# Gated delta rule with a mixture of experts: opening in groups, triangular solve moved to POOL, shared experts moved into the last tails

### Which function is being tuned?

```python
x = x + attn(layernorm(x))            # T = 2048, DIM = 256
x = x + ffn(layernorm(x))

# attn
qkv = silu(causal_conv(x @ W_qkv.T, conv_w, taps=4))    # 2048 channels
z = x @ W_z.T
beta = sigmoid(x @ W_b.T)
g = -exp(A_log) * softplus(x @ W_a.T + dt_bias)
q, k = l2norm(q) * 64 ** -0.5, l2norm(k)                # 8 heads, each used by 2 value heads
for t in range(T):                                      # S: 16 heads x 64 x 64
    S = S * exp(g[t])
    S = S + outer(k[t], (v[t] - k[t] @ S) * beta[t])
    o[t] = q[t] @ S
y = (norm_weight * rmsnorm(o) * silu(z)) @ W_out.T

# ffn
h = rmsnorm(x) * norm_w
w, ids = top_k(softmax(h @ router_w.T), 4); w /= sum(w)
routed = sum(w * (silu(g) * u) @ w2[ids])               # g, u = split(h @ w1[ids])
shared = (silu(h @ sg) * (h @ su)) @ sd
out = x + routed + shared
```

### Which lines change?

It does five things together. The opening loads, normalizes and transposes x in groups of 2, 6 and 8 blocks, by `bn_stats` on DVE and a biased, scaled copy on ACT, and puts the first projections and the steps of the gates between them. All 31 elimination steps of the solve go from DVE to POOL. The second tap of the convolution becomes a third accumulating instruction of DVE: the second ACT copy of `mul` and the POOL addition `sum` go away. The keys are no longer scaled on POOL (`ktb`); instead DVE scales the update (`up`), and each matmul of the state update takes 128 columns, so that there are half as many. At the end the results of the first 12 blocks and the late expert weights are loaded, and up to 12 shared items are issued, among the stages of the last two tails; the last loop has a place of its own for each of the 16 blocks, stores from it, and takes up to 8 loads at a time. All stages have new planned times, with tables of their own for the last two pairs; the planned distance between pairs goes from 95.20 to 94.99.

```diff
+GROUPS = ((0, 2), (2, NB // 2), (NB // 2, NB)) if NB > 4 else ((0, 2), (2, NB))
+SOON = max(NB - 4, 1)
-PAIR = 95.20
+PAIR = 94.99
...
+    out = [("norm", 0), ("turnx", 0)] + [("proj", 0, s, i) for s in range(2) for i in range(2)]
+    for g in range(1, len(GROUPS)):
+        out += [("norm", g), ("turnx", g)]
+        if g == 1:
+            out += [("mul", 0, s, i) for s in range(2) for i in range(2)]
+    return out + [(name, 0, s) for s in range(2) for name in ("tap", "sum", "silu")] + [("gate", 0)]
...
-        if item[1] == NB - 1 and item[0] in ("x2", "xn", "rt", "ex", "tk", "rank", "slot", "send") and step < NB - 3:
+        if not before and item[0] in FILL and item[1] >= NB - 2 and step < SOON:
             out.append(("experts", step))
...
         def _(sp):
...
+            load_x(0)
+            for dst, src in ((wqkv, w_qkv), (cw, conv_w)):
+                sp.dma_start(dst, src).then_inc(s_wq, 16)
+            for g in range(1, len(GROUPS)):
+                load_x(g)
...
-                if name == "oe" and ix[0] == NC - 1:
+                if name == "late":
                     sp.wait_ge(S["au_mm"], NC)
                     sp.wait_ge(S["s_out"], NC)
+                    load_results(0, 0, SOON)
                     load_experts(1)
-                    load_results(0, 0, NB - 1)
...
             for b in range(NB):
-                wait(sp, S["fin_out"], b - 3)
-                sp.dma_start(fin4[:, b % 4, :, :], rows[b]).then_inc(s_f[b % 4], 16)
+                wait(sp, S["fin_out"], b - 7)
+                sp.dma_start(fin[:, b, :, :], rows[b]).then_inc(s_f[b % 8], 16)
...
         def _(pool):
...
-                if name == "sum":
...
-                    g.tensor_tensor(ca[:, f % 2, :, :], ca[:, f % 2, :, :], conv_to(p, s_), ALU.add).then_inc(S["sum_out"], 1)
-                if name == "ktb":
...
+                if name == "el":
+                    p, j = ix
+                    rows, cols = H - 1 - j, j + 1
+                    step = EL * p + 2 * j
+                    t = solve_tmp[:, 0:rows * cols].rearrange("p (i k) -> p i k", i=rows)
+                    if j == 0:
+                        pool.wait_ge(S["lx_out"], p + 1)
+                        wait(pool, S["te_out"], 2 * p)
+                        pool.wait_ge(S["tl_out"], 2 * p + 2)
+                    else:
+                        pool.wait_ge(S["el"], step)
+                    g.tensor_tensor(t, nl[:, j + 1:H, j:j + 1].broadcast_to([P, rows, cols]),
+                                    tl[:, j:j + 1, 0:cols].broadcast_to([P, rows, cols]), ALU.mult).then_inc(S["el"], 1)
+                    pool.wait_ge(S["el"], step + 1)
+                    g.tensor_tensor(tl[:, j + 1:H, 0:cols], tl[:, j + 1:H, 0:cols], t, ALU.add).then_inc(S["el"], 1)
...
         def _(act):
...
-            a.activation(xsq, xc.rearrange("p b d -> p (b d)"), ACT.Square).then_inc(S["xsq_out"], 1)
...
+                for b in range(*GROUPS[g]):
+                    a.activation(xall[:, b, :], xall[:, b, :], ACT.Identity, bias=small[:, 0, b:b + 1],
+                                 scale=small[:, 2, b:b + 1]).then_inc(S["xn_out"], 1)
...
-                    a.activation(conv_to(p, s_)[:, i, :], from_[:, 1:1 + W2], ACT.Copy, scale=cw[:, u, 1:2]).then_inc(S["mul_out"], 1)
...
                 if name == "ue":
                     n, = ix
-                    act.wait_ge(S["u_mm"], n + 1)
+                    act.wait_ge(S["up_out"], n + 1)
...
         def _(dve):
...
-            def eliminate(p, j):
...
-                    for k in range(2, TAPS):
+                    for k in range(1, TAPS):
...
+                if name == "up":
+                    n, = ix
+                    dve.wait_ge(S["u_mm"], n + 1)
+                    v.tensor_tensor(rr, by_head(UR), ndb[:, n, :].unsqueeze(2).broadcast_to([P, KR, DH]), ALU.mult).then_inc(S["up_out"], 1)
...
-                wait(dve, s_o[b % 2], 16 * (b // 2))
-                v.tensor_tensor(frow[:, b % 2, :], two[:, 0, :], acc[:, b, :], ALU.add).then_inc(S["fin_out"], 1)
+                v.tensor_tensor(four[:, 0, :], four[:, 0, :], acc[:, b, :], ALU.add).then_inc(S["fin_out"], 1)
...
         def _(pe):
...
                 if name == "ku":
                     n, = ix
                     pe.wait_ge(S["ue_out"], n + 1)
-                    pe.wait_ge(S["ktb_out"], n + 1)
+                    pe.wait_ge(S["up_out"], n + 1)
                     wait(pe, S["s_out"], n)
-                    for h in range(KR):
+                    for kt in range(KT):
                         for hp in range(2):
-                            ins = mm(KU[half(hp), DH * h:DH * h + DH], ktb[half(hp), h, :], us[half(hp), h, :], start=True, stop=True)
+                            ins = mm(KU[half(hp), P * kt:P * kt + P], ktok[half(hp), n // 2 % 4, n % 2, kt, :],
+                                     rr[half(hp), 2 * kt:2 * kt + 2, :].rearrange("p r d -> p (r d)"), start=True, stop=True)
```

More of the change, by code:

```diff
@@ new lines @@
+END_0 = {
+    "dload": [(-62.3, 0), (-56.7, 1), (-53.9, 2), (-51.1, 3)],
+    "proj": [(-51.6, 0, 0), (-50.5, 0, 1), (-47.2, 1, 0), (-46.2, 1, 1), (-43.5, 2, 0), (-42.4, 2, 1), (-30.1, 3, 0), (-29, 3, 1),
+          (-21.4, 4, 0), (-20.3, 4, 1), (-19.3, 5, 0), (-18.2, 5, 1), (-9, 6, 0), (-8, 6, 1), (-6.3, 7, 0), (-5.2, 7, 1)],
+    "xload": [(-50.5,)],
+    "blank": [(-50.4,)],
+    "mul": [(-49.3, 0, 0), (-48.8, 0, 1), (-43.9, 1, 0), (-42.7, 1, 1), (-41.2, 2, 0), (-40.7, 2, 1), (-27.8, 3, 0), (-27.3, 3, 1),
+          (-18.7, 4, 0), (-18.2, 4, 1), (-17, 5, 0), (-16.5, 5, 1), (-6.8, 6, 0), (-6.3, 6, 1), (-4, 7, 0), (-3.5, 7, 1)],
+    "tap": [(-48.2, 0), (-42, 1), (-36.8, 2), (-25, 3), (-15.3, 4), (-12.4, 5), (-5.4, 6), (-2.6, 7)],
+    "silu": [(-45.2, 0), (-38.8, 1), (-25.8, 2), (-22, 3), (-12.3, 4), (-9.4, 5), (-2.4, 6), (0.5, 7)],
+    "ss": [(-28, 0), (-11, 1)],
+    "ssq": [(-22.2, 0), (-7.7, 1)],
+    "rpow": [(5.8, 0), (14.5, 1)],
+    "kt": [(8.9, 0), (14.8, 1)],
+    "kn": [(10.3, 0), (16.7, 1)],
+    "nd": [(11.8, 0), (13.4, 1), (18, 2), (19, 3)],
+    "scan": [(13, 0), (14.7, 1), (19.2, 2), (20.5, 3)],
+    "kb": [(13.8, 0), (20.2, 1)],
+    "ke": [(16.4, 0), (22.8, 1)],
+    "kk": [(27.3, 0), (30.6, 1), (32.4, 2), (37.9, 3)],
+    "nt": [(30.7, 0), (33.8, 1), (36.2, 2), (39.2, 3)],
+    "lg": [(41.1,)],
+    "kqs": [(42.4, 0), (115.1, 1), (120.4, 2), (126.8, 3)],
+    "ebload": [(42.5, 0), (115.1, 1), (120.4, 2), (126.8, 3)],
[25 rows of a table added]
+    "osq": [(132.7, 0), (156.2, 1)],
+    "nin": [(135.9, 0), (157.5, 1)],
+    "npow": [(139.6, 0), (166.2, 1)],
+    "yn": [(143.2, 0), (169.8, 1)],
+    "yt": [(144.9, 0, 0), (146.7, 0, 1), (171.6, 1, 0), (173.9, 1, 1)],
+    "yg": [(145.7, 0, 0), (147.5, 0, 1), (173.1, 1, 0), (175.3, 1, 1)],
+    "op": [(148.9, 0), (177.3, 1)],
+    "x2": [(153.1, 0), (181.6, 1)],
+    "xin": [(153.2, 0), (181.7, 1)],
+    "lnp": [(154.9, 0), (197, 1)],
+    "xn": [(155.6, 0), (199.2, 1)],
+    "rmp": [(156.9, 0), (201.7, 1)],
+    "hh": [(159.3, 0), (202.5, 1)],
+    "base": [(159.4, 0), (202.5, 1)],
+    "hr": [(160.5, 0), (206.5, 1)],
+    "ht": [(161.5, 0), (210.4, 1)],
+    "htb": [(162.6, 0), (213, 1)],
+    "rt": [(163.2, 0), (214.3, 1)],
+    "mx": [(164.6, 0), (215.1, 1)],
+    "ex": [(165.3, 0), (215.9, 1)],
+    "tk": [(167.3, 0), (218.4, 1)],
+    "rank": [(170, 0), (221.1, 1)],
+    "slot": [(171.8, 0), (222, 1)],
+    "send": [(173.6, 0), (224.1, 1)],
+    "blanks": [(173.6, 0), (224.2, 1)],
+}
@@ new lines @@
+END_1 = {
+    "dload": [(-62.3, 0), (-56.7, 1), (-53.9, 2), (-51.1, 3)],
+    "proj": [(-51.6, 0, 0), (-50.5, 0, 1), (-47.2, 1, 0), (-46.2, 1, 1), (-43.5, 2, 0), (-42.4, 2, 1), (-30.1, 3, 0), (-29, 3, 1),
+          (-21.4, 4, 0), (-20.3, 4, 1), (-19.3, 5, 0), (-18.2, 5, 1), (-9, 6, 0), (-8, 6, 1), (-6.3, 7, 0), (-5.2, 7, 1)],
+    "xload": [(-50.5,)],
+    "blank": [(-50.4,)],
+    "mul": [(-49.3, 0, 0), (-48.8, 0, 1), (-43.9, 1, 0), (-42.7, 1, 1), (-41.2, 2, 0), (-40.7, 2, 1), (-27.8, 3, 0), (-27.3, 3, 1),
+          (-18.7, 4, 0), (-18.2, 4, 1), (-17, 5, 0), (-16.5, 5, 1), (-6.8, 6, 0), (-6.3, 6, 1), (-4, 7, 0), (-3.5, 7, 1)],
+    "tap": [(-48.2, 0), (-42, 1), (-36.8, 2), (-25, 3), (-15.3, 4), (-12.4, 5), (-5.4, 6), (-2.6, 7)],
+    "silu": [(-45.2, 0), (-38.8, 1), (-25.8, 2), (-22, 3), (-12.3, 4), (-9.4, 5), (-2.4, 6), (0.5, 7)],
+    "ss": [(-28, 0), (-11, 1)],
+    "ssq": [(-22.2, 0), (-7.7, 1)],
+    "rpow": [(5.8, 0), (14.5, 1)],
+    "kt": [(8.9, 0), (14.8, 1)],
+    "kn": [(10.3, 0), (16.7, 1)],
+    "nd": [(11.8, 0), (13.4, 1), (18, 2), (19, 3)],
+    "scan": [(13, 0), (14.7, 1), (19.2, 2), (20.5, 3)],
+    "kb": [(13.8, 0), (20.2, 1)],
+    "ke": [(16.4, 0), (22.8, 1)],
+    "kk": [(27.3, 0), (30.6, 1), (32.4, 2), (37.9, 3)],
+    "nt": [(30.7, 0), (33.8, 1), (36.2, 2), (39.2, 3)],
+    "lg": [(41.1,)],
+    "kqs": [(42.4, 0), (102.6, 1), (107.9, 2), (127, 3)],
+    "ebload": [(42.5, 0), (102.6, 1), (108, 2), (127, 3)],
[25 rows of a table added]
```

(206 more changed lines are left out.)

315 lines of the change are left out of this document (164 added, 151 removed), and 95 rows, old and new, of tables (CHAIN, END_0, END_1, FRONT).

### What does the profiler show before the change?

How to read it: one execution, slowest core, us unless ns; L and a number is a source line. 1 busy time by engine, 2 the same in 40 slices (tenths; PEclk the granted TensorE clock), 3 DMA queues, 4 the chain that set the end, 5 groups by cost and what they waited for, 6 DMA issues and landing times.

```text
span 1273.2 us, 32965 instructions
## 1 busy us (share of the span) xinstructions
PE 978.7 (77%) x12871; PEld 819.2 (64%) x12871; DVE 822.4 (65%) x1859; ACT 530.0 (42%) x1042; POOL 557.4 (44%) x507
## 2 busy tenths in 40 slices
PE   0685599789889879978977986886785799989940
PEld 0573577667778677767867776775674467767730
DVE  5227867877896986888689698779333343333345
ACT  1343365256355544625635453451332224434410
POOL 2034454465364555546445554543342105545530
PEclk9768689769779976977987897697697999999975
DMA  5373302055326706714640670661796814444346
GB/s 213 75 193 95 96 11 60 23 149 149 89 63 155 182 23 164 190 39 114 160 124 21 169 200 23 160 169 34 178 350 250 276 42 126 128 123 130 110 144 204
DMA packets 182359, 165.67 MB, mean 130 GB/s; under 512 B 75699, under 2 KB 174908, under 8 KB 181312
## 3 DMA queue, kind: packets, MB, share of 16 engines
q1 hardware_dynamic: 172272, 144.60, 41.3%
q0 software_dynamic: 7632, 16.87, 4.2%
q10 hardware_dynamic: 2304, 2.10, 0.5%
HBM read 66.03 MB, written 101.55 MB: 132 GB/s over the span
## 4 chain that ended last, share of the span: by engine, by line
PE 38%; DVE 33%; issue 11%; POOL 7%; DMA 7%; ACT 3%; SPq 1%; DVEq 0%; POOLq 0%; ACTq 0%
DVE arena L829 6%; DVE arena L832 6%; PE ps L1305 6%; PE ps L1093 4%; POOL nrm L503 3%; DVE arena L845 3%; PE ps L1156 3%; PE ps L1238 3%; PE ps L1102 2%; PE ps L1328 2%; DMA out<-work 2%; POOL slotted L580 2%; DVE work L920 2%; DMA work<-htd 2%; PE ps L1296 2%
## 5 line engine op out<-in xcount | busy, mean ns | idle before, releaser
L1093 PE MATMUL ps<-work,arena 128*128 128x259 f32 x512 | 164.0, 475 | 18.8 <-DVE arena L845 16.3
L531 POOL TENSOR_TENSOR arena<-arena 128x512 f32<-128x512 f32 x64 | 84.7, 1324 | 141.6 <-DVE arena L845 141.5
L1093 PEld LDWEIGHTS ps<-work,arena 128*128 128x128 f32 x512 | 116.3, 238 | 45.6 <-DVE arena L845 18.8
L591 POOL DMA_INDIRECT picked<-work x95 | 93.4, 983 | 113.0 <-DVE work L1026 64.2
L845 DVE SCALAR_TENSOR_TENSOR arena<-ps,cw,arena 128x256 f32<-128x256 f32 x256 | 107.1, 475 | 55.3 <-ACT arena L640 55.2
L1016 DVE TENSOR_TENSOR work<-work,ps 128x128 f32<-128x128 f32 (+1 forms) x111 | 34.0, 307 | 139.7 <-ACT work L746 113.2
L832 DVE TENSOR_TENSOR arena<-arena 128x31 f32<-128x31 f32 (+15 forms) x248 | 117.8, 475 | 8.5
L829 DVE TENSOR_TENSOR arena<-arena 128x31 f32<-128x31 f32 (+15 forms) x248 | 104.1, 420 | 7.5 <-POOL arena L511 1.3
L1305 PE MATMUL ps<-arena,work 128*128 x380 | 102.0, 391 | 7.1 <-issue 6.2
L646 ACT ACTIVATE arena<-arena 128x512 f32<-128x512 f32 x64 | 40.3, 629 | 157.6 <-POOL arena L531 157.6
L580 POOL DMA_INDIRECT slotted<-hr,slots x64 | 65.1, 1016 | 79.8 <-DVE slots L983 65.2
(11 more groups left out here) (223 smaller groups left out, 2328.2 us busy)
## 6 DMA issues: line engine op xcount, KB each, us to landing
slotted<-blank SPq DMA_DIRECT2D x17, 4128.0 KB, 20.1
arena<-in_w SPq DMA_DIRECT2D x2, 6528.0 KB, 18.6
work<-slotted SPq DMA_DIRECT2D x95, 129.0 KB
arena<-tab SPq DMA_DIRECT2D x64, 128.0 KB, 3.4
work<-tab SPq DMA_DIRECT2D x64, 128.0 KB, 3.3
arena<-picked SPq DMA_DIRECT2D x16, 512.0 KB, 4.8
work<-xtd SPq DMA_DIRECT2D x8, 259.0 KB, 10.5
arena<-in_x SPq DMA_DIRECT2D x1, 2048.0 KB, 8.5
```

The costliest lines, as they stand in the source:

```text
L531: g.tensor_tensor(ca[:, f % 2, :, :], ca[:, f % 2, :, :], conv_to(p, s_), ALU.add).then_inc(S["sum_out"], 1)
L591: g.indirect_dma_start(out=picked, out_offset=bass.IndirectOffsetOnAxis(ap=to, axis=0), in_=yrow[:, j % SLOTS, :], in_offset=None, bounds_ ...
L1093: ins = mm(to[:, 0:WX], wqkv[:, k, m:m + P], xt2[:, p % 3, k, :], start=k == 0, stop=k == KD - 1)
```

### How fast was the old version?

| | before |
|---|---|
| time, median of 3 runs | 1275.51 us (1269.92 to 1276.7) |
| time of the profiled execution | 1274.97 us |
| span of its profile | 1273.2 us |
| granted TensorE clock, mean | 0.839 |
| PE busy | 978.7 us (77%) |
| DVE busy | 822.4 us (65%) |
| POOL busy | 557.4 us (44%) |
| ACT busy | 530.0 us (42%) |
| chain that ended last, by engine | PE 38%, DVE 33%, issue 11%, POOL 7%, DMA 7%, ACT 3% |

### What was predicted before the run?

PE and DVE were taken to share the limit in the middle, which would move to POOL for 0 gain; opening 10 to 15, tails 20 and last loop 12 us sum to about 44 us, so 1232 us, range 1186 to 1275 us.

### What happened to the run time?

Faster: a run takes 5.6% less time than it did.

The changed kernel took 1202.46 us (median, 1201.84 to 1203.27) against 1275.4 us for the kernel before: a ratio of 0.9436, 95% interval 0.9408 to 0.9465, about 73 us less.

What follows compares the result with a forecast made beforehand.

Steps and rivals of the forecast that it cites:

- a gain counted as 0: Middle of the kernel: the distance between pairs was to stay about as it is, so 0 us.
- the limit would move from DVE to POOL: Middle, 95 us stretch: POOL rises to about 85 us, DVE falls to about 65 us, PE does nearly the same work.
- The solve's cost on POOL: Middle: solve estimated at 46 us of a 95 us stretch on POOL, against 24 us on DVE, ratio 1.9.
- Opening: Start of the kernel: first projection by groups before 20 us instead of 63.4 us, gain 10 to 15 us.
- The subtraction for a first solve 15 us longer on POOL: Start of the kernel: the first solve runs some 15 us longer on POOL, which limits the gain there.
- Tails: End: transposed results loaded ahead of late weights and up to 12 shared items within the tails, gain 20 us.
- Last loop: Last loop: sixteen places instead of two end the waits for stores, the loads then set the pace, gain 12 us.
- The rival: Middle: POOL, nearly full, makes each of 8 pairs some 7 us longer, 56 us, about 1287 us; slower had chance 0.16.

### Why was the prediction right on the time and wrong on most of its parts?

The kernel before took 1275.4 us and the changed one 1202.46 us; forecast were 1232 us and a range from 1186 to 1275 us. The direction was right and the time lies in the range, but the parts of the sum were not: a gain counted as 0 was the largest, and a gain of 20 us was a loss. That these misses partly cancel, so that the time stayed within the range, was luck: without the gain in the middle it would have been about 1256 us, and without the loss at the tails about 1178 us, below the range.

**Main cause: the distance between the eight pairs of token blocks fell from 104.1 to 96.5 us.** That is 53.5 us in seven distances, three quarters of the 73.1 us of the two spans. The prediction said that the limit would move from DVE to POOL and that the distance would stay. That is the step that failed. What brought the gain is the new division of work and the new order (the planned places of all stages) together; in these runs neither does it alone. With the new division (solve on POOL; second tap and update scaling on DVE) in the old order the distance was 110.3 us and the kernel took 1326.11 us; with the new order and the old division it was 104.8 us, and 1259.39 us. Within the new order each half of the division is needed: with the solve back on DVE the distance was 103.1 us (DVE busy for 85 us of it), with the taps and the key scaling put back it was 105.2 us (POOL busy for 86 us), against 96.5 us with DVE at 68 and POOL at 73 us. The clock is not the cause: over four pairs the granted clock of TensorE was 0.82 before and 0.87 after on average, but PE was busy for 87.8 and 86.3 us of a pair, so its own work became shorter by only 1.5 of the 7.6 us. The rest is idle time of PE that went away: its waits for DVE fell from 58.9 to 18.8 us in four pairs. With the solve back on DVE in the new order they are 43.3 us, with the whole old division in the new order 48.7 us, and with the new division in the old order 84.6 us.

**How the order enters.** Each engine carries its part out in the planned order, so an instruction that has to wait holds all behind it. With the new division in the old order, DVE reached the transposition of the solved systems 12.9 us a pair before POOL had solved them. The state update behind it came late, and PE stood still for 13.5 us a pair. The old order leaves 42 us for the solve, the new one 53.5 us, and in the changed kernel this wait is 10.7 us in four pairs. So the longer solve is almost hidden behind its reader's later place. No run moves this reader alone, so how much of the step from 110.3 to 96.5 us is its place, and how much the other new places, was not taken apart.

**The solve's cost on POOL was put too high.** Forecast were 46 us in a stretch of 95 us, from a ratio of 1.9 between a POOL and a DVE instruction of 512 columns. Measured were 145.1 + 129.0 = 274.1 us for eight pairs, 34 us a pair, against 117.8 + 104.1 = 221.9 us on DVE: a ratio of 1.24. The steps of the solve have 31 to 256 columns, and the shortest took 238 ns on POOL and 192 ns on DVE. So POOL came to 73 us a pair and not to 85. The GPSIMD Engine Reference of the Trainium skill (section Engine selection) puts GpSimd at about half VectorE's speed for elementwise work on two inputs. This case agrees at 512 columns (two-input operations of POOL took 1067 to 1453 ns on average, DVE's 682 ns: 1.6 to 2.1) and not for these short steps (1.24). Part of the low ratio is DVE's own: with the solve put back on DVE in the changed kernel, and so without the tap sums on POOL, it took only 91.4 + 85.3 = 176.7 us, so 274.1 is 1.55 times the less disturbed DVE time. The groups of the solve over the whole kernel, in the changed kernel and before (between the bars: busy us, mean ns of one):

```profile
L786 POOL TENSOR_TENSOR arena<-arena 128x31 f32<-128x31 f32 (+15 forms) x248 | 145.1, 585 | 19.4
...
L783 POOL TENSOR_TENSOR arena<-arena 128x31 f32<-128x31 f32 (+15 forms) x248 | 129.0, 520 | 16.5
```
```profile
L832 DVE TENSOR_TENSOR arena<-arena 128x31 f32<-128x31 f32 (+15 forms) x248 | 117.8, 475 | 8.5
L829 DVE TENSOR_TENSOR arena<-arena 128x31 f32<-128x31 f32 (+15 forms) x248 | 104.1, 420 | 7.5 <-POOL arena L511 1.3
```

**Opening: right in direction, too small.** Forecast were 10 to 15 us; the first systems were ready 29.7 us earlier. The first projection started at 11.3 us, as forecast (before 20 us). The subtraction for a first solve 15 us longer on POOL failed: between the transpositions ahead of and behind this solve passed 40.9 us, against 43.2 us before, since DVE had carried out work planned among the steps: the taps of the next pair, and from 150.1 to 154.1 us a wait for PE. Of the 52.1 us by which the first projection came earlier, 52.1 - 29.7 = 22.4 us did not reach the first systems; how much of this the gates took, as the prediction had it, was not taken apart.

**Tails: a gain of 20 us was forecast, 24.8 us were lost** from the first transposition of the last pair to the first routed tile of the expert phase. The loss arises at the end of this stretch: from the last state update to the first routed tile it was 1039.3 - 966.7 = 72.6 us before and 980.9 - 876.2 = 104.7 us after, 32.1 us more, and ahead of it 7.3 us were gained. The forecast took it that the transposed results, loaded ahead of the late weights, free the shared experts. These results did land early, at 883.7 us; but in the changed order SyncE's wait for the last state stands ahead of the load of the early expert weights, which the shared experts need too. SyncE began to wait at about 840 us, after the last solve, and could have issued that load then; it did so at 881.8 us, behind the results and the late weights. All compute engines stood still from 878 to 919 us. With the early load ahead of that wait and the late one behind it, and nothing else changed, the kernel took 1171.85 us, 30.6 us less, and the stretch from the last state update 77.7 us (878.1 to 955.8 us). That is still 5 us more than before, so placing shared experts in the tails did not shorten this stretch even then. Where those 5 us go was not taken apart.

**Last loop: size about right, limit wrong.** Forecast were 12 us, measured 15.5 us from the last routed tile to the end. The waits for stores are gone. The forecast had the loads set the pace then. They don't: a block follows every 1.52 us (1190.94 - 1189.42), and its three additions on DVE are what the chain shows.

**The rival came true in part.** The strongest way to a slower kernel was a full POOL that makes each pair about 7 us longer, with about 1287 us. The changed kernel doesn't show it. The edits that load POOL with 85 or 86 us a pair do. With the solve alone moved to POOL in the old order the distance was 116.0 us, 11.9 us more than before; with the second tap and the key scaling put back in the new order it was 105.2 us, 8.7 us more than in the changed kernel. In the latter ACT waits 18 us a pair for POOL's tap sums.

### What carries over to other kernels?

Moving work to a slower engine, where each engine runs in a fixed order, has to go together with moving the readers of its result: here the reader, left where the faster engine's result was due, stopped its own engine and everything planned behind it for 12.9 us a pair. Add up the busy time of every engine after the move, with durations of the sizes that move and not of the largest ones. When several loads are to be ahead of a stage, list all that the stage waits for and look in the issuing engine's order for a wait that stands in front of any of them.

### What did the runs show of the hardware?

In these traces a DVE instruction with two SBUF inputs takes longer beside a tensor operation of POOL. In the timeline of the kernel before, a solve step of 112 columns takes 0.26 us, and the one of the same size behind it, which overlaps an addition of 512 columns on POOL, 1.26 us: it ends 0.13 us after POOL's addition. A step of 135 columns without POOL takes 0.30 us again (start, us).

```profile
126.22 0.26 DVE L829 TENSOR_TENSOR arena<-arena 128x112 f32<-128x112 f32 x1
126.51 1.26 DVE L832 TENSOR_TENSOR arena<-arena 128x112 f32<-128x112 f32 x1
127.81 0.30 DVE L829 TENSOR_TENSOR arena<-arena 128x135 f32<-128x135 f32 x1
```
```profile
126.38 1.26 POOL L531 TENSOR_TENSOR arena<-arena 128x512 f32<-128x512 f32 x1 [3.22 <-DVE arena L845]
```

The Trainium skill (GPSIMD Engine Reference, section Specifications) says that GpSimd shares SBUF interfaces with VectorE and that DVE instructions with two SBUF inputs contend with it; this trace agrees, with 1.26 against 0.26 us. Over the whole kernel the solve on DVE took 221.9 us in the kernel before, with the tap sums and key scaling on POOL. In the new order it took 227.1 us with them (126.7 + 100.4, the old division put back) and 176.7 us without them (the solve alone put back), so the order does not explain these 50 us. POOL's own short steps may suffer in the same way (one of 255 columns took 1.75 us beside a two-input operation of DVE of 1.23 us, where the same step took 0.68 us elsewhere), but no run isolates it.
